# Inverse root of the feed-forward layer norm: integer seed and Newton steps on VectorE instead of logarithm and exponential on ScalarE

### What does this kernel compute?

```python
def _layernorm(x, axis=-1, eps=1e-05):
    m = jnp.mean(x, axis=axis, keepdims=True)
    v = jnp.var(x, axis=axis, keepdims=True)
    return (x - m) / jnp.sqrt(v + eps)
...
        gate = jax.nn.silu(_bitlinear(x, w_gate))      # x: 8 x 256 tokens, width 256, inner width 1024
        up = _bitlinear(x, w_up)
        return _bitlinear(gate * up, w_down)
...
    x = _layernorm(x + _L0_ffn_ref(x, L0_ffn_w_gate, L0_ffn_w_up, L0_ffn_w_down), axis=-1)
```

### Which lines change?

In the feed-forward part ScalarE no longer computes the inverse root. VectorE waits for the variance (`lub`), makes a seed by integer arithmetic on its bits, takes two Newton steps of three instructions each, and copies the result to `lrb`, from where `norm_end` goes on as before. The SiLU table is loaded once ahead of the part, and the table of logarithm and exponential once behind it.

```diff
                 ffn_hidden(b, 0)
-                if not first:
-                    act.preload_act_table_set("natural_log_exp_and_others")
-                    inverse_root("f", b.near(-1))
-                act.preload_act_table_set("silu_and_others")
 
             pl, w = plan_f, f_b
+            act.preload_act_table_set("silu_and_others")
             ffn_quantised(Batch(0))
...
             ffn_hidden(Batch(B - 1), 1)
             act.preload_act_table_set("natural_log_exp_and_others")
-            inverse_root("f", Batch(B - 1))
...
                 norm_start("f", b, halves(resb), 1e-5)
+                dve.wait_ge(b_lnu, norms.place("f", b) + 1)
+                link(dve.tensor_scalar(l1b[:, :].bitcast(I32), lub[:, :].bitcast(I32), -0.5, ROOT_SEED, ALU.mult, ALU.add))
+                for src, dst in ((l1b, lrb), (lrb, l1b)):
+                    link(dve.tensor_tensor(dst[:, :], src[:, :], src[:, :], ALU.mult))
+                    link(dve.scalar_tensor_tensor(l2b[:, :], dst[:, :], -0.5, lub[:, :], ALU.mult, ALU.mult))
+                    link(dve.scalar_tensor_tensor(dst[:, :], l2b[:, :], 1.5, src[:, :], ALU.add, ALU.mult))
+                link(dve.tensor_copy(lrb[:, :], l1b[:, :]))
+                dve.sem_inc(b_lnr, 1)
```

### What did one profiled run look like?

The page is one execution under the profiler, slowest core; times in us unless marked ns, Lnnn a source line. Parts: engine busy times, 40 slices in busy tenths (PEclk is TensorE's granted clock), DMA queues, the critical chain, the costliest instruction groups (busy, mean ns, idle before and its releaser), DMA issues. The chain is left out here.

```text
span 1961.4 us, 37402 instructions
## 1 busy us (share of the span) xinstructions
PE 1690.5 (86%) x13074; PEld 1089.6 (56%) x13103; DVE 1464.9 (75%) x4137; ACT 953.2 (49%) x3228; POOL 362.7 (18%) x301
## 2 busy tenths in 40 slices
PE   6998899989999788796665999997899999856995
PEld 2334466636664444474333666664576766656884
DVE  5997799779986999566895787877577777722776
ACT  3563466435653455124784565564566566502221
POOL 0663055305550455000000000000000000011111
PEclk9998999989999899856786897888899999967998
DMA  6442143222331122102910000000011111014330
GB/s 225 114 138 92 46 113 103 69 56 85 107 88 30 50 62 48 45 34 78 224 71 1 1 2 2 1 2 1 22 44 54 55 44 44 1 41 116 101 118 9
DMA packets 78986, 124.28 MB, mean 63 GB/s; under 512 B 17422, under 2 KB 49551, under 8 KB 75216
## 3 DMA queue, kind: packets, MB, share of 16 engines
q1 hardware_dynamic: 76976, 117.68, 20.6%
q0 software_dynamic: 1824, 4.21, 0.6%
HBM read 89.31 MB, written 31.24 MB: 61 GB/s over the span
## 5 line engine op out<-in xcount | busy, mean ns | idle before, releaser
L1815 POOL TENSOR_TENSOR scan_out<-scan_out,bc 128x512 f32<-128x512 f32 x256 | 324.7, 1269 | 458.3 <-DVE gs L1281 369.3
L1326 DVE TENSOR_TENSOR_SCAN scan_out<-gbank,dbx 128x512 f32<-128x512 f32 x256 | 313.2, 1223 | 18.6 <-ACT dbx L776 1.3
L1953 PE MATMUL ybank<-scan_out,ident 128*128 128x512 f32 x512 | 292.8, 654 | 21.1 <-POOL scan_out L1815 20.6
L1914 PE MATMUL cbank<-gs,a_part 128*128 128x8 f16 x5120 | 169.3, 167 | 13.8 <-DVE gs L1313 12.0
L772 ACT ACTIVATE gbank<-ee,a_coef 128x504 f32<-128x504 f32 x256 | 173.5, 678 | 8.3 <-DVE scan_out L1326 2.4
L1285 DVE TENSOR_TENSOR dbx<-um,bc 128x504 f32<-128x504 f32 x256 | 170.9, 667 | 1.1 <-ACT dbx L776 1.0
L1834 POOL DMA_INDIRECT xs_dram<-x_row,pos_u x16 | 15.7, 980 | 837.6 <-DVEq L1752 833.0
L1914 PEld LDWEIGHTS cbank<-gs,a_part 128*128 128x128 bf16 x5120 | 149.8, 98 | 19.0 <-DVE gs L1313 12.7
L806 ACT ACTIVATE s_cur<-cbank 128x16 f32<-128x16 f32 x256 | 46.8, 183 | 207.9 <-PE cbank L1914 207.9
L1953 PEld LDWEIGHTS ybank<-scan_out,ident 128*128 128x128 f32 x512 | 78.3, 192 | 102.4 <-POOL scan_out L1815 89.1
L1907 PEld LDWEIGHTS cbank<-pparts,identb 128*128 128x128 bf16 x768 | 53.4, 103 | 145.6 <-ACT v_stage L790 76.5
(11 more groups left out here) (288 smaller groups left out, 3521.4 us busy)
## 6 DMA issues: line engine op xcount, KB each, us to landing
bc<-bcd SPq DMA_DIRECT2D x64, 512.0 KB, 4.9
w<-in_w SPq DMA_DIRECT2D x11, 1024.0 KB, 4.9
xs_dram<-no_row SPq DMA_DIRECT2D x1, 8995.0 KB, 56.2
kT_dram<-x_row SPq DMA_DIRECT2D x32, 256.0 KB, 5.1
v_dram<-v_stage SPq DMA_DIRECT2D x32, 256.0 KB, 4.8
x_kT<-kT_dram SPq DMA_DIRECT2D x8, 1024.0 KB, 4.8
x_v<-v_dram SPq DMA_DIRECT2D x8, 1024.0 KB, 4.9
v_ctx<-in_ctxT SPq DMA_DIRECT2D x32, 128.0 KB, 4.9
```

Of the source, the lines that this page charges most:

```text
L1326: dve.tensor_tensor_scan(hh[:, u % 2].rearrange("p b t -> p (b t)"), gbank[u % 2][:, :], dbx[:, u % 2].rearrange("p b t -> p (b t)"), 0.0, ...
L1815: pool.tensor_tensor(hc[:, u % 2, :], hh[:, u % 2].rearrange("p b t -> p (b t)"), bc[:, u // 4, 1, :], ALU.mult).then_inc(hc_ready, 1)
L1914: ins = pe.matmul(cbank[u % 2][:, m * B:(m + 1) * B], a_parts[a][:, k, m * P:(m + 1) * P], gs2[:, g, k * B:(k + 1) * B], start=False, stop ...
L1953: pe.matmul(ybank[u % 4][:, :], ident[:, :], hc[:, u % 2, :], start=False, stop=True, skip_group_check=True).then_inc(hc_used, 1)
```

### What were the times without the change?

| | |
|---|---|
| median of three runs | 1966.39 us (1962.31 to 1967.43) |
| the profiled execution | 1963.19 us, span 1961.4 us |
| busy share of the span: PE, DVE, ACT, POOL | 86%, 75%, 49%, 18% |
| mean granted TensorE clock | 0.896 |

### What did the forecast say?

The prediction took VectorE to set the feed-forward stage's pace: 11.7 us for seven chains, less 2.6 us of slack, plus 1.0 us at the last gap, +10.1 us in sum; forecast 1976.0 us, range 1970.5 to 1981.0 us.

### Did it help?

Change in run time: +0.66%.

| | before | after |
|---|---|---|
| median, runs | 1962.42 us, 10 (1951.78 to 1967.79) | 1974.28 us, 10 (1972.67 to 1977.18) |
| profiled span | 1961.4 us | 1973.2 us |

The kernel became slower by 11.9 us; the ratio of the times is 1.0066, with a 95% interval of 1.0044 to 1.0089.

The account below looks back on a forecast made before the run.

Parts of the forecast that it names:

- The pace: Feed-forward stage, about 935 to 1050 us: VectorE sets the pace, idling only 0.45 us ahead of the next batch's gated product.
- The chain: Seven feed-forward batches: eight dependent VectorE steps of 0.20 us plus 0.1 us variance wait, 7 x 1.67 = 11.7 us added.
- The last gap: After the feed-forward part's last batch: variance to square grows from 0.75 to about 1.75 us, +1.0 us.
- The slack: VectorE's waits for TensorE at the gated product: about 2.6 us in steady batches, taken off the chain's cost.
- The long wait of 4.0 us: One of VectorE's five waits at the gated product, taken for the first batch's and left out of the slack.
- nothing comes back of the work that left ScalarE: Seven batches: two 1.28 us loads and two activations leave ScalarE each batch, hidden behind VectorE's second half; no gain.
- The strongest other outcome: Feed-forward stage: 6.6 us of waits offset 12.7 us, TensorE runs earlier; near 1969 us, no slower by 0.3%; same: 0.15.

### Why was the prediction right, and which of its terms were off?

The main cause of the slowdown is VectorE's own time in the feed-forward stage. VectorE goes from one instruction to the next there, and the change puts eight dependent instructions of two columns each into seven of its eight batches and behind the last: seven times 1.90 us, of which waits of 2.7 us take up a part. With the chain run twice the steady batch went from 16.02 to 17.59 us, 0.196 us for each of the eight more instructions, and the stage's stretch from 121.1 to 134.2 us. With ScalarE's loads and activations put back beside the chain the stretch was 121.06 us against 121.11, so the work that ScalarE got rid of gave nothing back beside the chain.

The sum as measured, on the stretch from batch 1's first gated product to the attention part's first norm:

```
seven batches: variance to next product 0.09 -> 1.98 us     7 x 1.90 = +13.3
waits of VectorE for TensorE that the chain fills           -2.7
two gated products, 1.54 -> 1.41 us each                    -0.3
the last gap, variance to square, 0.75 -> 1.97 us           +1.2
the last rounding no longer stands behind a table load      -0.6
sum                                                         +10.9   (stretch: 121.11 - 109.92 = +11.19)
```

The 0.3 us left over is rounding and the small gaps between instructions that come back where a wait goes.

Point by point:

- The pace. The prediction held that VectorE sets it and that nothing would come back from ScalarE in the steady batches. The changed kernel has no short wait of VectorE for TensorE at the gated product left, and ScalarE waits 11.8 us for VectorE's scaled tile (5.4 us of it in the last batch). This held.
- The chain. It was put at eight steps of 0.20 us plus 0.1 us for the variance, 1.67 us a batch, and measured 1.90 us. The steps were right (0.196 us), and so was the variance (the seed starts 0.20 us behind it, where the product started 0.09 us behind it); the term was too small because the product behind the chain comes 0.40 us after the copy starts, twice a step, with the wait and the signal in between. Over seven batches the term was 1.6 us too small.
- The last gap was put at +1.0 us and measured +1.2 us, for the same reason.
- The slack. 2.6 us were forecast, 2.7 us of waits went, and two products got shorter besides. The long wait of 4.0 us was rightly left out of the slack, but it is not the first batch's, as the prediction had it: it is that of batch 1, and no norm stands ahead of it.
- That nothing comes back of the work that left ScalarE missed 0.6 us. In the last batch before, the rounding on ScalarE began at 1041.02 us, just as the SiLU table's load ended (1039.73 + 1.28 us), 1.36 us after the scaling had begun; in the changed kernel it begins 0.79 us after.
- The strongest other outcome, no slowdown because the long wait recurs as slack and ScalarE lets TensorE run earlier, did not come: the wait is 3.95 us after the change as it was 3.96 before, and with ScalarE's work alone removed the stretch shortened by only 2.0 us.

The two terms that were too small (by 1.6 and 0.2 us) and the gains that were missed (1.0 us with the shorter products and the slack) cancel in part: 10.1 us were forecast, 11.2 us came in the stretch. That the forecast of 1976.0 us lies only 1.7 us from the measured 1974.28 us is partly luck: it started from 1966.39 us, 4.0 us above the median of ten runs, and the rise of 11.9 us was larger than the one that it added. Of the remaining 0.6 us between the spans (11.8 in all), the start of the stretch came 0.6 us earlier, and 1.2 us came behind it, where VectorE's longest wait for TensorE, in the expert part near the program's end, grew from 46.7 to 48.0 us. With ScalarE's work put back beside the same chain that wait was 46.3 us, so its growth does not follow from the chain.

One part of the cost was the place. With the same chain behind the second half's scaling the kernel took 1970.64 us and the stretch 118.5 us: a steady batch was still 15.87 us long, but the last batch's chain then ran in a wait of VectorE for TensorE. So the work on VectorE is the cause, and its place decides only what of it falls into a wait.

The loads themselves read on the trace as 1.28 us each. In the last batch before, the logarithm began 1.29 us after its load began (1037.98 to 1039.27 us), with the instruction ahead ending 0.02 us before the load. The Trainium skill, in "ScalarE: Activation LUTs", section "What ACT_TABLE_LOAD costs", states about 1283 ns for the load and 1380 ns more for a drain, 2.66 us for a switch. The load agrees; the second part shows in none of these rows, and by the trace a switch is worth 1.3 us.

### What carries over to other kernels?

Work that moves off an engine with idle time costs its full length where it lands on the engine that sets the pace, less the waits that it fills: count the waits of the receiving engine in that stage first, and take the length of a dependent chain of tiny instructions from the distance of their starts, not from their durations. Count also the step behind the chain's end, where the next large instruction waits for it. If such a chain has to stand on the busy engine, put it where that engine waits for something else.

### What did the runs show of the hardware?

A dependent VectorE instruction on 128 x 2 elements starts 0.196 us after the one that it waits for, although it runs only 0.16 us: with the chain run twice eight such steps took 1.57 us. Instructions on tiles of the same size with no wait between them start 0.07 to 0.13 us apart. VectorE in the changed kernel:

```profile
978.82 0.17 DVE L1505 TENSOR_SCALAR qv<-qv 128x2 f32<-128x2 f32 x1
978.89 0.22 DVE L1506 TENSOR_SCALAR qv<-qv,wmean 128x2 f32<-128x2 f32 x1
979.02 0.22 DVE L1507 TENSOR_SCALAR qv<-qv,wmean 128x2 f32<-128x2 f32 x1
```

So by these rows the waiting for the one ahead, and not the arithmetic, is some 0.07 to 0.13 us of each 0.196 us step. The Trainium skill, in "VectorE: DVE Perf Modes", section "The DRAIN you can't avoid", says that an instruction that is not held starts before the one ahead has drained; the trace agrees, with 0.07 us between starts where the first one runs 0.17 us.
